# Layer-norm scale and shift moved into ScalarE's copies, slot numbers carried in node rows, and a re-spaced, deeper node pipeline in a graph network kernel

### What is the reference?

```python
x = layernorm(x + GCN_MLP(x))        # L0, edge weights
x = layernorm(x + edge_GAT(x))       # L1, 8 heads, edge features
x = layernorm(x + GAT2(relu(GAT1(x))))   # L2, 4 heads, self loops
x = layernorm(x + GCN2(x))           # L3

# x: (50000, 256) float32; 25000 edges (src, dst), sorted by dst, weights, 64 features each
def GCN2(x):
    x = x + relu(gcn(layernorm(x) * ln6_g + ln6_b, W6, b6))
    x = x + relu(gcn(layernorm(x) * ln7_g + ln7_b, W7, b7))
    return x @ Wp.T + bp
def gcn(x, W, b):                    # loops added, symmetric norm from the degrees
    return segment_sum((x @ W.T)[row] * norm[:, None], col, n) + b
```

### Which lines change?

The layer-norm gain is no longer multiplied into W6 and W7, and the shift's product is no longer added through a three-row bias product. Both are applied by ScalarE while it copies the transposed operand out of PSUM, where features are partitions; in the node layers this copy becomes two. The table of slot numbers `node_tab_d` and the gathers `find_slots` are removed: x1 rows have 264 columns, column 256 holds the slot number, and `project_edges` copies it out of the rows it gathers. In `first_pass` the residual add is done by half a group and the banks are waited for by tile. In the node layers the second norm's output is transposed two slots after it (one before), later steps move by one or two slots, and the buffers X3, X4, X5 and y7 become deeper. There are 209 node slots in place of 207.

```diff
--- before.py
+++ after.py
@@ -109,11 +109,10 @@
         sorted_words = dram("sorted_words", (2, SORT + 2), I32)
         edge_fields = dram("edge_fields", (EP, 16), I32)
         edge_pair = dram("edge_pair", (EP, 4), I32)
-        node_tab_d = dram("node_tab_d", (NP, 2), I32)
         sums = dram("sums", (SUM_ROWS, D))
         edge_rows = dram("edge_rows", (EP, D))
         xw = dram("xw", (NP, RW))
-        x1, x3 = dram("x1", (NP, D)), dram("x3", (NP, D))
...
@@ -132,10 +131,11 @@
         wp = keep("wp", [P, 2, D])
         mlp_bias = keep("mlp_bias", [P, 2])
         ones3 = keep("ones3", [3, P], BF16)
-        bias3 = {n: keep(f"bias3_{n}", [3, RW], BF16) for n in ("b2", "fc", "c6", "c7", "bp")}
-        fc_all, gat_all, b6_all, b7_all, c6_all, c7_all, bp_all = (
-            keep(n, [P, D]) for n in ("fc_all", "gat_all", "b6_all", "b7_all", "c6_all", "c7_all", "bp_all"))
+        bias3 = {n: keep(f"bias3_{n}", [3, RW], BF16) for n in ("b2", "fc", "bp")}
+        fc_all, gat_all, b6_all, b7_all, bp_all = (
+            keep(n, [P, D]) for n in ("fc_all", "gat_all", "b6_all", "b7_all", "bp_all"))
         gat_bias = keep("gat_bias", [P, 2])
+        ln_gain, ln_shift = keep("ln_gain", [P, 2, 2]), keep("ln_shift", [P, 2, 2])
         eps = keep("eps", [P, 1])
         eps_sq = keep("eps_sq", [P, 1])
...
@@ -263,21 +258,9 @@
                                                 start=k == 0, stop=k == 1)
                 last.then_inc(products, 1)
 
-                pe.wait_ge(cols_ready, 1)
-                for l, w in enumerate((w6t, w7t)):
-                    for k in range(2):
-                        last = nc.tensor.matmul(ps_r[:, l, 0:D], ln_cols[:, l, k, :], w[:, k, :],
-                                                start=k == 0, stop=k == 1)
-                last.then_inc(products, 1)
-
             def dve_part(dve):
...
@@ -304,8 +284,6 @@
                     for w, s, d in ((wa, "as1", "ad1"), (wb, "as2", "ad2")):
                         attend(w[:, k, D:D + 4], w[:, k, 0:D], rows[s], 4)
                         attend(w[:, k, D + 4:RW], w[:, k, 0:D], rows[d], 4)
-                    for l, (dst, src) in enumerate(((w6, w6t), (w7, w7t))):
-                        st.then(nc.vector.tensor_scalar(dst[:, k, :], src[:, k, :], g_col[:, l, k:k + 1], None, ALU.mult))
                 attend(v_e[0:64, 0:AUX], we[0:64, :], rows["attn_e"], 8, slice(0, 64))
                 attend(v_e[64:128, AUX:2 * AUX], we[64:128, :], rows["attn_e"], 8, slice(64, 128))
 
...
@@ -390,7 +366,7 @@
                 fence = ph.sb("fence", [1, 1], I32)
                 dst_i, ew, pair = ph.sb("dst", [P, ET], I32), ph.sb("ew", [P, ET]), ph.sb("pair", [P, ET, 4], I32)
                 pair_loaded, paired, pair_stored = ph.sem("pair_loaded"), ph.sem("paired"), ph.sem("pair_stored")
-                aux = ph.sb("aux", [P, NT, AUX])
+                aux, aux1 = ph.sb("aux", [P, NT, AUX]), ph.sb("aux1", [P, NT, AUX])
                 aux_set, aux_stored = ph.sem("aux_set"), ph.sem("aux_stored")
                 turned = ph.ps("turned", [P, 2 * SW])
                 filled, numbered, loaded = ph.sem("filled"), ph.sem("numbered"), ph.sem("loaded")
@@ -427,6 +403,8 @@
                     nc.gpsimd.memset(aux[:, :, 0].bitcast(I32), DEFAULT_ROW).then_inc(aux_set, 1)
                     nc.gpsimd.memset(aux[:, :, 1], 1.0).then_inc(aux_set, 1)
                     nc.gpsimd.memset(aux[:, :, 2:AUX], 0.0).then_inc(aux_set, 1)
+                    nc.gpsimd.iota(aux1[:, :, 0].bitcast(I32), [[1, NT]], base=0, channel_multiplier=NT).then_inc(aux_set, 1)
+                    nc.gpsimd.memset(aux1[:, :, 1:AUX], 0.0).then_inc(aux_set, 1)
 
                     nc.gpsimd.memset(pair[:, :, :], 0).then_inc(paired, 1)
                     pool.wait_ge(paired, 1)
@@ -466,7 +444,9 @@
                 def _(act):
                     act.wait_ge(aux_set, 3)
                     act.dma_start(xw.rearrange("(p t) c -> p t c", p=P)[:, :, D:RW], aux[:, :, :]).then_inc(aux_stored, 16)
-                    act.wait_ge(aux_stored, 16)
+                    act.wait_ge(aux_set, 5)
+                    act.dma_start(x1.rearrange("(p t) c -> p t c", p=P)[:, :, D:RW], aux1[:, :, :]).then_inc(aux_stored, 16)
+                    act.wait_ge(aux_stored, 32)
 
                 @block.tensor
                 def _(pe):
...
@@ -638,8 +614,8 @@
                     pool.wait_ge(written[n % 7], 16 * batch * (n // 7))
                 for c in range(n * batch, (n + 1) * batch):
                     nc.gpsimd.indirect_dma_start(
-                        out=node_tab_d[:, :], out_offset=bass.IndirectOffsetOnAxis(ap=t["scatter_idx"][:, c:c + 1], axis=0),
-                        in_=row[:, c, :], in_offset=None, bounds_check=NP - 1, oob_is_err=False).then_inc(written[n % 7], 16)
+                        out=x1[:, :], out_offset=bass.IndirectOffsetOnAxis(ap=t["scatter_idx"][:, c:c + 1], axis=0),
+                        in_=row[:, c, :], in_offset=None, element_offset=D, bounds_check=NP - 1, oob_is_err=False).then_inc(written[n % 7], 16)
 
             def fetch(pool, n):
                 if n >= 7:
@@ -661,30 +637,6 @@
                     pool.wait_ge(landed[b], 16 * ET // 7)
 
             return begin, step, end
-
-
-        def find_slots(ph, t):
-
-            loc2 = ph.sb("loc2", [P, ET, 2], I32)
-            moved = ph.sem("loc_moved")
-            landed = [ph.gather_sem(f"loc_landed{b}") for b in range(7)]
-            batch = 4
-
-            def step(pool, n):
-                if n >= 7:
-                    pool.wait_ge(landed[n % 7], 16 * batch * (n // 7))
-                for c in range(n * batch, (n + 1) * batch):
-                    nc.gpsimd.indirect_dma_start(
-                        out=loc2[:, c, :], out_offset=None, in_=node_tab_d[:, :],
-                        in_offset=bass.IndirectOffsetOnAxis(ap=t["gather_idx"][:, c:c + 1], axis=0)).then_inc(landed[n % 7], 16)
-
-            def end(pool):
-                for b in range(7):
-                    pool.wait_ge(landed[b], 16 * ET // 7)
-                nc.gpsimd.tensor_copy(t["loc"][:, :], loc2[:, :, 0]).then_inc(moved, 1)
-                pool.wait_ge(moved, 1)
...
@@ -1279,11 +1231,11 @@
 
             t = order[DST]
             with phase("proj") as ph:
-                rows, own = ph.sb("rows", [P, 2, GE, D]), ph.sb("own", [P, 2, GE, D])
...
@@ -1304,6 +1256,8 @@
                     for g in range(EG):
                         s = g % 2
                         pool.wait_ge(rows_free, g + 1)
+                        if g >= 2:
+                            pool.wait_ge(placed, g - 1)
                         for j in range(GE):
                             c = g * GE + j
                             nc.gpsimd.indirect_dma_start(
@@ -1363,6 +1317,8 @@
                     dve.sem_inc(et_out, 2)
                     with dve.Fori(0, half) as k:
                         for s in range(2):
+                            dve.wait_ge(landed[s], 16 * GE * (k + 1))
+                            nc.vector.tensor_copy(t["loc"][:, bass.ds((2 * k + s) * GE, GE)], rows[:, s, :, D].bitcast(I32)).then_inc(placed, 1)
                             for j in range(GE):
                                 b = (GE * s + j) % 2
                                 dve.wait_ge(turned, tile_no(k, s, j) + 1)
...
@@ -1527,7 +1483,7 @@
                     def store_x1(k, u):
                         g, b = group(k, u), u % 2
                         sp.wait_ge(ln1.normed, g + 1)
-                        sp.dma_start(over_nodes(x1)[:, bass.ds(g * GN, GN), :], x1_out[:, b, :, :]).then_inc(x1_stored[b], 16)
+                        sp.dma_start(over_nodes(x1)[:, bass.ds(g * GN, GN), 0:D], x1_out[:, b, :, :]).then_inc(x1_stored[b], 16)
 
                     def store_h2a(k, u):
...
@@ -1612,22 +1568,24 @@
                         g, s = group(k, u), u % 2
                         pe.wait_ge(z_flat, g + 1)
                         if isinstance(k, int):
-                            upto(pe, r1_done, k, g, NG)
+                            upto(pe, r1_done, k, 2 * g, 2 * NG)
                             upto(pe, a_taken, k, GN * (g - 4), GN * NG)
-                        upto(pe, b_taken, k, GN * (g - 6), GN * NG)
                         for j in range(GN):
+                            upto(pe, b_taken, k, GN * (g - 7) + j + 1, GN * NG)
                             nc.tensor.matmul(ps_h[:, j, 0:D], ones3[:, :], bias3["b2"][:, 0:D], start=True, stop=False)
                             for c in range(2):
                                 last = nc.tensor.matmul(ps_h[:, j, 0:D], zt[:, s, c, j * P:(j + 1) * P], w2[:, c, :], start=False, stop=c == 1)
-                        last.then_inc(z_made, 1)
+                            if j % 2 == 1:
+                                last.then_inc(z_made, 1)
 
                     def product_a(k, u):
                         g, s = group(k, u), u % 2
                         pe.wait_ge(a_flat, g + 1)
```

(74 more changed lines are left out.)

74 lines of the change are left out of this document (28 added, 46 removed).

### Where does the old version spend its time?

How to read it: one execution, slowest core, us unless ns; L and a number is a source line. 1 busy time by engine, 2 the same in 40 slices (tenths; PEclk the granted TensorE clock), 3 DMA queues, 4 the chain that set the end, 5 groups by cost and what they waited for, 6 DMA issues and landing times. The chain is left out here.

```text
span 8044.4 us, 104388 instructions
## 1 busy us (share of the span) xinstructions
PE 5777.1 (72%) x26988; PEld 4303.3 (53%) x26988; DVE 5052.0 (63%) x13127; ACT 4097.6 (51%) x8982; POOL 3830.5 (48%) x3414
## 2 busy tenths in 40 slices
PE   0794069889999799577669968899685880483087
PEld 0784047666766577455556645777454550252054
DVE  6100357877777511487547788657787973574398
ACT  0353347777777522144556635556443883354233
POOL 0757767666666276212877501036311227203677
PEclk9997579999999888688889978999887895687588
DMA  4674666666666455375768756787566875796586
GB/s 53 194 241 155 208 182 225 220 220 220 215 222 227 146 193 193 125 237 196 258 234 261 231 178 222 277 277 257 170 232 218 318 261 195 259 328 210 204 315 243
DMA packets 751452, 1774.26 MB, mean 221 GB/s; under 512 B 159564, under 2 KB 345170, under 8 KB 750766
## 3 DMA queue, kind: packets, MB, share of 16 engines
q1 hardware_dynamic: 574366, 1505.15, 53.3%
q0 software_dynamic: 126016, 255.86, 11.9%
q10 hardware_dynamic: 50768, 9.83, 1.0%
HBM read 894.27 MB, written 884.01 MB: 221 GB/s over the span
## 5 line engine op out<-in xcount | busy, mean ns | idle before, releaser
L1885 POOL TENSOR_TENSOR nodes_x<-nodes_x,bp_all 128x512 f32<-128x512 f32 x196 | 248.8, 1271 | 1368.6 <-DVE nodes_x L1985 1207.1
L1560 POOL DMA_INDIRECT first_got<-sums,first_xw_in x392 | 402.8, 1028 | 437.5 <-PE first_ps_t L1586 325.5
L1123 DVE SCALAR_TENSOR_TENSOR sum_run<-sum_run,not_first_d,sum_rows 128x256 f32<-128x256 f32 x588 | 286.1, 487 | 336.3 <-ACT sum_rows L1093 318.2
L1632 PE MATMUL first_ps_h<-wa,first_at 128*128 128x264 f32 x1568 | 391.2, 405 | 102.1 <-DVE first_x_in L1745 85.0
L1621 PE MATMUL first_ps_h<-w,first_zt 128*128 128x256 f32 x1568 | 453.8, 413 | 0.0
L1893 PE MATMUL gat_f_node_h<-w,nodes_t 128*128 128x256 f32 x1536 | 442.0, 411 | 0.0
L1038 POOL DMA_INDIRECT sum_rows<-h3b,loc x196 | 191.1, 975 | 489.6 <-POOLq L177 430.2
L1632 PEld LDWEIGHTS first_ps_h<-wa,first_at 128*128 128x128 f32 x1568 | 303.7, 199 | 169.3 <-issue 66.1
L1146 PE MATMUL sum_carry<-sum_run,carry_mat_d 128*128 128x256 f32 x6 | 3.0, 603 | 535.3 <-DVEq L1126 535.3
L1893 PE MATMUL gat_s_node_h<-w,nodes_t 128*128 128x256 f32 x1080 | 371.8, 476 | 0.0
L1644 PE MATMUL first_ps_h<-wb,first_bt 128*128 128x264 f32 x1568 | 367.0, 388 | 6.3 <-ACT first_h2a_out L1705 5.0
(11 more groups left out here) (476 smaller groups left out, 18208.8 us busy)
## 6 DMA issues: line engine op xcount, KB each, us to landing
sums<-sum_run SPq DMA_DIRECT2D x112, 896.0 KB, 4.2
x<-first_x_out SPq DMA_DIRECT2D x196, 512.0 KB, 6.6
first_xw_in<-xw SPq DMA_DIRECT2D x98, 528.0 KB, 4.7
h2a<-first_h2a_out SPq DMA_DIRECT2D x98, 528.0 KB, 7.5
h2b<-first_h2b_out SPq DMA_DIRECT2D x98, 528.0 KB, 5.6
project_x<-in_x SPq DMA_DIRECT2D x98, 512.0 KB
xw<-project_rows SPq DMA_DIRECT2D x98, 512.0 KB, 3.2
first_x_in<-in_x SPq DMA_DIRECT2D x98, 512.0 KB, 5.8
```

What stands on the lines that cost most here:

```text
L1123: st.then(nc.vector.scalar_tensor_tensor(run[:, s, j, :], prev, t["not_first"][:, g * GE + j:g * GE + j + 1], rows[:, u, j, 0:D], ALU.mult ...
L1560: nc.gpsimd.indirect_dma_start(out=got[:, b, j, :], out_offset=None, in_=sums[:, :], in_offset=bass.IndirectOffsetOnAxis(ap=xw_in[:, b, j, ...
L1632: last = nc.tensor.matmul(ps_h[:, j, 0:RW], at[:, s, c, j * P:(j + 1) * P], wa[:, c, :], start=c == 0, stop=c == 1)
L1885: nc.gpsimd.tensor_tensor(x, x, bp_all[:, None, :].broadcast_to([P, self.M, D]), ALU.add).then_inc(self.x3_biased, 1)
```

### How long did it take before?

| | us or share |
|---|---|
| median of 3 runs | 8,034.78 us |
| profiled execution, its own time | 8,046.19 us |
| span in the trace | 8,044.4 us |
| TensorE busy | 5,777.1 us, 72% |
| VectorE busy | 5,052.0 us, 63% |
| ScalarE busy | 4,097.6 us, 51% |
| GpSimd busy | 3,830.5 us, 48% |
| mean granted TensorE clock | 0.859 |
| weighted-sum stage with node slots, 5,900 to 6,000 us | PE 80.75, DVE 90.07, ACT 50.33, POOL 11.27 us of 100; DMA share 0.68 |
| slot pass `gat_out`, 6,400 to 6,500 us | PE 84.69, DVE 91.36, ACT 86.80, POOL 28.23 us of 100; DMA share 0.90 |

### What was expected?

No single engine was taken to bound the whole kernel, so it went by stage: first pass 80, entry pass 90, row fetch 80, weighted sums 15, less 10 of costs, 255 us in all, so 7,780 us, range 7,680 to 7,890.

### Faster or slower?

Run time went up by 0.7%.

The changed kernel takes 8,085.95 us, the median of 7 runs (8,070.12 to 8,107.26), against 8,033.51 us (8,018.80 to 8,051.97) before: a ratio of 1.007, interval 1.0051 to 1.0089. It is slower by 0.7%, where 3.2% faster was forecast. The profiled execution took 8,085.95 us itself; its span is 8,084.2 us, the mean granted TensorE clock 0.855.

A forecast was written before the change was run, and what follows sets the result against it.

The forecast's parts named there:

- The row-fetch stages: Two row-fetch stages, TensorE busy 99.6%: bias products go, ScalarE gets two more copies a slot; 80 us less after overlap and extra slots.
- TensorE's 110 us: Row-fetch stages: bias products taken off TensorE, 1.1 us a slot over 98 slots, 110 us before deductions.
- The first pass: First pass: finer waits remove most of TensorE's 130 us idle on residual add and bank copies; 80 us less taken.
- The entry pass: Entry pass: slot gathers leave GpSimd, ending ScalarE's store wait; DMA bounds next at 280 to 300 us; 90 us less.
- The weighted sums: Weighted-sum stages: VectorE is 90% busy and its work stays; deeper buffers give 15 us less at most.
- The strided stores and wider rows: First pass's strided 1,024-byte stores and the wider gathered rows: a cost of perhaps 5 us.
- the bad case: Scattered stores and strided-table gathers stretch first pass and edge projection by a quarter each, about 540 us; slower overall: 0.03.
- the parts that I had given nothing or a cost: Two later passes bound by VectorE and DMA: nothing; ScalarE's split copies cost perhaps 5 us, wider rows and strided stores 5.
- the sum's 255: Whole kernel: 80 + 90 + 80 + 15 - 10 = 255 us less.

### Why was the prediction wrong?

The forecast was 7,780 us; the kernel took 8,085.95, 0.7% more than the 8,033.51 before. Three of its terms failed, one of them badly.

**The row-fetch stages: forecast 80 us less, measured 157 us more. This is the main cause of the outcome.** The step that failed: TensorE at 99.6% busy was taken for the limit, and ScalarE at 68% for an engine with room for two more copies a slot (one turn of the node layers' pipeline, two tiles). What set the slot was a circle through two engines that were each about 70% busy. Near the head of ScalarE's in-order list stands the square root of the output norm, which waits for the last result of VectorE in the slot before; the copies out of PSUM and the outputs y6 and h6 stand behind it; VectorE starts when h6 is there. What is added in that circle is added to every slot, as long as nothing else is slower. The change added to it twice: four scaled copies in place of two plain ones (1.91 for 1.06 us), and, with the longer slot, VectorE's second bias add now runs into an addition of GpSimd in about every other slot (2.09 us for 0.66, 1,407 ns on the mean). A slot took 9.86 us after 8.46, over 98 slots.

The proofs, each by one edit. With the output norm moved one slot later, which opens the circle and keeps all work, the changed kernel took 7,764.49 us, 321 less, and a slot 7.14 us. With the node layers' copies made plain and single, leaving out gain and shift, it took 7,931.1 us, 155 less, and a slot 8.39, with the collisions gone as well. With GpSimd's addition of the last bias left out it took 8,007.42, 79 less, and a slot 9.18. In the kernel before, the two copies cut into four plain ones cost 9 us: it is the scale and bias by partition that cost, not the number. By the Trainium skill, ScalarE: Activation LUTs, What ACT_TABLE_LOAD costs, each [128,1] pointer operand of an ACTIVATE adds about 93 ns; the trace agrees for two of them, 378 ns plain and 555 scaled for 128x256.

**TensorE's 110 us were real and worth nothing here.** The term was even too small: priced at the 1.1 us a slot of the products' records, the list fell by 1.6 us a slot, from 8.12 to 6.50 where nothing else held it. And yet, with the copies as cheap as before, the slot stayed at 8.39 us. The kernel before had two limits of nearly one height, the circle at 8.4 and TensorE at 8.1: with the circle alone opened it took 7,990.34 us, 39 less, and TensorE was then busy 200.00 of 200 us. Either repair alone is worth 0 to 39 us; together they bring the slot to 7.1. A busy share near 100% showed that TensorE was close to being the limit, not that it was the only one. The Trainium skill, Perfetto Trace Analysis, Identifying the Most-Contended Engine, warns that matmul busy time is no good measure of headroom, and the trace agrees: the 99.65% of the row fetch stood at 8.3 us a slot where the list alone needs 8.1. The same section judges TensorE by the busy share of its weight loads, which I did not look at: it was 70.80% in that window, below VectorE's 74.36%. No share of one engine shows a circle through two.

**The first pass: forecast 80 us less, measured 3.4 less.** The step that failed: two idle times of TensorE, 85.0 us for the residual and 44.5 for the banks, were added up as if each could be taken away by itself. The waits for the banks did go (60.5 us before the bias product became 16.6), and the wait for the residual grew from 85.0 to 119.6: TensorE came earlier to the same late VectorE. VectorE holds the group, and is itself held by GpSimd's addition of a bias: with it left out, the kernel was 103 us faster than the change, in one run, and a group of four tiles took 15.83 us for 17.15. On top, the split of the residual add made VectorE's loop longer, and it stood still once a turn: 11 gaps, 7.1 us the longest, with 62 instruction packets for 8 in 1,200 us, which I read as its instructions being loaded again. With the add in one piece these were gone, the kernel took 8,072.56 us, 13 less and not clear of the noise, and the first pass was 25 us shorter in the trace, 28 shorter than before the change. In its steady part a group took 17.03 us, just as in the kernel before (17.04), so there the finer bank waits brought nothing; the 28 us came ahead of it, and their cause stays open. How VectorE's time divides between waits for GpSimd and its own list was not taken further, and no other way to shorten the loop was tried.

**The entry pass: forecast 90, measured 77.0.** The size was about right. The trace fits the reasoning: with the slot gathers gone ScalarE's wait for the store fell from 163.3 to 84.5 us, and DMA's share in the window from 3,900 us rose from 0.74 to 0.93, which makes it the likely next limit. No run takes the gathers away alone.

**The weighted sums: forecast 15 less, measured about 4 more** over the first two (the second together with the slot pass behind it), and nothing to speak of in the third. The strided stores and wider rows, feared at 5 us and in the bad case 540, cost nothing that shows: both stages that have them became a little shorter. The start gained 22.7 us, which the sum had left out, and why was not looked into.

Together, by the spans of the two traces: 237 us of the miss are the row fetch, 77 the first pass, 32 the entry pass and the sums, and the parts that I had given nothing or a cost give 51 back: 295 us, which is the sum's 255 and the 40 us by which the span grew.

What stays open is why GpSimd's addition meets VectorE's second bias add so often in the change and hardly with a slot of 8.4 us (756 ns on the mean before the change, 710 with the copies plain and single); with the output norm one slot later, at 7.1 us a slot, it meets it again (1,078 ns). That it costs 0.7 us a slot in the change is measured; the phase is not explained.

### What carries over to other kernels?

Before giving work to an engine that is 70% busy, read one turn of the steady loop in the timeline and follow the in-order lists round: if an item at the head of a list waits for the last item of another engine's list, every microsecond put on the stretch between them is paid in every turn while nothing else is slower, whatever the busy shares say. Moving that item one slot later (here an output norm's square root, at the cost of one buffer) costs no work and was worth 4% on top of the change. And idle times that end on different releasers are not to be added up: ask for each one what would come last if it were gone.

### What did the runs show of the hardware?

- Scale and bias by partition on ScalarE: 128x256 takes 555 ns as Identity with both, 378 as a plain copy out of PSUM. In a row all of it stays: four scaled copies took 1.91 us and four plain ones 1.18, 0.18 us less for each. Cutting a plain copy in two costs little: four took 1.18 us, two of twice the size 1.06.
- An addition of VectorE (128x512, both inputs in SBUF) took 2.09 us where it overlapped GpSimd's 1.28 us addition, and 0.66 to 0.79 elsewhere. The batch-norm statistics were not stretched (0.41 to 0.43 us each). The Trainium skill, SBUF — State Buffer, SBUF: two separate sides, tells of an exclusive lock between VectorE operations with two SBUF inputs and GpSimd's; the 2.09 us agree with a wait for it, and with GpSimd's addition left out every one took 0.66 to 0.69. But VectorE's record begins 0.25 us ahead of GpSimd's, and no run here separates the lock from other delays.
- After one instruction of a loop of VectorE's was split into two, VectorE stood still for up to 7.1 us about every 103 us, and TensorE behind it for 3.2 to 5.3 us. 62 instruction packets moved in 1,200 us, against 8 before and 9 with the instruction whole again, which fits a loop loaded anew each turn. The Trainium skill, Advanced Engine Details and Errata, ISA Cache, gives the sizes of the instruction caches; no run here measures them.
- The second product of the first pass ran at a mean of 427 ns after and 405 before, with the granted clock in the stretch from 1,700 us at 0.97 and 1.00. The longest of its waits for the residual add had grown from 2.2 to 5.3 us.
